# Between two layers: the order of normalisation, copies and gate products, and two more PSUM banks for the gates

## The chip, the cores and the metric

The kernel runs on one core of a Trainium2 chip. A core has a matrix engine (TensorE, PE in the profile, with its weight loads as PEld), a vector engine (VectorE, DVE), a scalar engine (ScalarE, ACT), GpSimd (POOL) and a queue engine for transfers (SyncE, SP). Each takes its own instructions in order, and they wait for one another through semaphores. The metric is the device time of one execution in microseconds (us). Less is better.

## The reference

Two layers over 2048 tokens (4 sequences of 512) of width 256, in fp32:

```python
x = L0_attn_x
xn = _layernorm(x, axis=-1)
x = x + _L0_attn_ref(xn, ...) + _L0_ffn_ref(xn, ...)   # linear attention; 32 experts, 8 per token, and a shared one
xn = _layernorm(x, axis=-1)
x = x + _L1_attn_ref(xn, ...) + _L1_ffn_ref(xn, ...)   # gated recurrence; 8 experts, 2 per token, and a shared one
return x
```

The change lies at the second `_layernorm` and the first products of layer 1. There the shared expert's gate is `silu(h @ sh_gate_w.T)`, and the routing scores are `softmax(h @ gate_weight.T)`.

## The kernel before

The program is written out per engine, with semaphores set by hand; what stands first in an engine's function runs first on that engine. Tokens lie in 16 tiles of 128 (one token a partition); a quarter is four tiles. Layer 0 ends with 159 expert blocks whose results are added by indirect DMA into three arrays in memory (`accs`). Then comes the passage between the layers, quarter by quarter (quarters of layer 1 are numbered 4 to 7, `c` in `norm_*(c)`, `to_width(c)` and `width_out(c)`):

- VectorE adds the partial sums to `acc` (L1638 for `sum_b`, then `sum_up`, L1644, for `sum_a`), takes mean and variance (`norm_stats`, L1323 and L1326), and, once ScalarE has taken the square root, makes the factor and the shift (`norm_scale`, L1332 and L1333).
- ScalarE takes the root (`norm_std`, L1091), normalises the quarter (`norm_apply`, four instructions at L1097), and copies turned tokens from PSUM to `xn` (`width_out`, two copies at L1104).
- TensorE turns a quarter (`to_width`, eight transposes at L669, which wait for `norm_apply` of that quarter and for the copies of the quarter before), and multiplies each turned tile by the shared expert's gate weights with the 8 routing columns beside them (`gates1`, L690; `gates1(c)` counts its quarters from 0). In the trace every fp32 product stands as two records.
- A gate product lands in one PSUM bank, `gate_bank(t)`. VectorE copies its 8 routing columns (L1672), and then ScalarE takes the silu of the rest (`shared_silu`, L1117) into SBUF. Only then may the bank be written again. Layer 1 goes round banks 0 to 3, so the product of tile t waits for the silu of tile t-4.

After the 16 gate products TensorE runs the recurrence's keys and queries (`recurrence_product`, L984, banks 7 and 5), the slot sums of the routing (L701 to L705), the shared expert's remaining 16 tiles (L738, L747, L758) and, with the recurrence between them, the 39 expert blocks of layer 1.

Of the kernel before, what the change touches and what calls it, by code (L numbers as in the profile page):

```python
# [20 lines left out]
NBLK = T // BLK  # L21
NT = T // P
# [96 lines left out]


TABLE_AT = 2
EXPERTS1_AT, TABLE1_AT, DECAY_AT = 0, 1, 3


# [8 lines left out]
def build(nc, x_nat, w_attn, sh_gu0, sh_dn0, wgu0, wdn0, vecs, rows, consts, wgu1, wdn1, sh_gu1, sh_dn1, w_kq,  # L133
          w_og, out):
    with ExitStack() as ctx:
        def sem(name):
            return ctx.enter_context(nc.semaphore(name))

        banks = ctx.enter_context(nc.psum_tensor("banks", [P, 8, BLK], F32))
        bank = [banks[:, i, :] for i in range(8)]  # L140
# [213 lines left out]
        sh_silu = sem("sh_silu")  # L354
# [63 lines left out]
        def blk(c):  # L418
            return slice(c * BLK, (c + 1) * BLK)
# [8 lines left out]
        def width_bank(k):  # L428
            return bank[4 + 2 * k]
# [8 lines left out]
            return gates_a[:, t - NT, :] if t - NT < GATES_RING else gates_b[:, t - NT - GATES_RING, :]  # L438

        def gate_bank(t):  # L440
            return bank[2 * (t % 2)] if t < NT else bank[t % 4]

        def rows_of(g):
            return xb[:, g % RING, :]
# [216 lines left out]
        def _(pe):  # L661
# [21 lines left out]
            def gates1(c):  # L683
                pe.wait_ge(normed, 2 * NBLK + 2 * c + 2)
                pe.wait_ge(shared_in[1], 32)
                for t in range(NT + 4 * c, NT + 4 * c + 4):
                    if t >= NT + 4:
                        pe.wait_ge(sh_silu, t - 3)
                    for k in range(KD):
                        mm = pe.matmul(gate_bank(t)[:, 0:GATES1], xn[:, k, t % NT * P:(t % NT + 1) * P],  # L690
                                       shw1[:, k, 0:GATES1], start=k == 0, stop=k == 1)
                    mm.then_inc(sh_gate_mm, 1)
# [15 lines left out]
            def expert_row(n):  # L708
                pe.wait_ge(expert_done, n + 1)
                pe.wait_ge(sh_added, n * NT + (TABLE1_AT if n else TABLE_AT))  # L710
                if n:
                    mm = pe.matmul(bank[6][0:1, D:D + COLS1], e_col1[:], cst[:, C_ID:C_ID + COLS1],
                                   start=True, stop=True, skip_group_check=True)
                else:
                    for j, cols in enumerate((P, COLS0 - P)):
                        mm = pe.matmul(bank[6][0:1, D + j * P:D + j * P + cols], e_col[:, j, :],
                                       cst[:, C_ID:C_ID + cols], start=True, stop=True, skip_group_check=True)
                mm.then_inc(table_mm, 1)
# [56 lines left out]
            def beside_tile0(t):  # L775
                if t == TABLE_AT:
                    expert_row(0)
# [200 lines left out]
            def recurrence_product(w):  # L978
                if w == 0:
                    pe.wait_ge(normed, 4 * NBLK)  # L980
                    pe.wait_ge(kq_in, 16)
                for b in range(BATCH):
                    for k in range(KD):
                        mm = pe.matmul(bank[7 - 2 * w].rearrange("p (i s) -> p i s", s=CH), kq[:, k, w, b, :],  # L984
                                       xn[:, k, :].rearrange("p (i b s) -> p b i s", b=BATCH, s=CH)[:, b],
                                       start=b == 0 and k == 0, stop=b == BATCH - 1 and k == 1)
                mm.then_inc(kq_mm, 1)
# [5 lines left out]
            for c in range(NBLK):  # L993
                for k in range(KD):
                    to_width(NBLK + c, k)
                if c >= 1:
                    gates1(c - 1)
            gates1(NBLK - 1)
            recurrence_product(0)
            recurrence_product(1)  # L1000
            slot_sums(1)
# [82 lines left out]
        def _(act):  # L1084
# [3 lines left out]
            def norm_std(c):  # L1088
                tiles = slice(4 * (c % NBLK), 4 * (c % NBLK) + 4)
                act.wait_ge(var_done, c + 1)  # L1090
                v.activation(rstd[:, tiles], mean_var[:, tiles, 1], ACT.Sqrt, bias=eps).then_inc(std_done, 1)  # L1091

            def norm_apply(c):
                act.wait_ge(rstd_done, c + 1)
                at = 4 * (c % NBLK)
                for t in range(at, at + 4):
                    last = v.activation(tok[:, t, :], acc[:, t, :], ACT.Identity, bias=nmr[:, t:t + 1],  # L1097
                                        scale=rstd[:, t:t + 1])
                last.then_inc(nat_normed, 1)

            def width_out(c):
                for k in range(KD):
                    act.wait_ge(width_tp, 2 * c + k + 1)
                    v.copy(xn[:, k, blk(c % NBLK)], width_bank(k)).then_inc(normed, 1)  # L1104
# [6 lines left out]
            def shared_silu(t):  # L1111
                act.wait_ge(sh_gate_mm, t + 1)
                if 2 <= t < NT:
                    act.wait_ge(sh_hid, t - 1)
                if t >= NT:
                    act.wait_ge(logits_out, t - NT + 1)
                v.activation(silu_of(t), gate_bank(t)[:, 0:SHARED], ACT.Silu).then_inc(sh_silu, 1)  # L1117
# [109 lines left out]
                rows_by_chunk(sum_b, accs[2], slice(4 * q, 4 * q + 4), sums_b[q])  # L1227
            norm_std(NBLK)
            for c in range(NBLK, 2 * NBLK):
                if c + 1 < 2 * NBLK:  # L1230
                    norm_std(c + 1)
                norm_apply(c)
                if c > NBLK:
                    width_out(c - 1)
            for c in range(NBLK):
                for t in range(NT + 4 * c, NT + 4 * c + 4):
                    shared_silu(t)
                if c == 0:
                    width_out(2 * NBLK - 1)
            act.wait_ge(score_done, 3)  # L1240
            v.activation(pick1[:], score1[:], ACT.Exp).then_inc(softmax_exp, 1)
            act.wait_ge(kq_mm, 1)
# [66 lines left out]
        def _(dve):  # L1309
# [3 lines left out]
            def link(ins):  # L1313
                links[0] += 1
                ins.then_inc(chain, 1)
                dve.wait_ge(chain, links[0])

            def norm_stats(c):
                tiles = range(4 * (c % NBLK), 4 * (c % NBLK) + 4)
                if c < NBLK:  # L1320
                    dve.wait_ge(x_in[c], 16)
                for t in tiles:
                    last = v.bn_stats(bn[:, t, :], acc[:, t, :])  # L1323
                link(last)
                for t in tiles:
                    last = v.bn_aggr(mean_var[:, t, :], bn[:, t, :])  # L1326
                last.then_inc(var_done, 1)

            def norm_scale(c):
                dve.wait_ge(std_done, c + 1)  # L1330
                tiles = slice(4 * (c % NBLK), 4 * (c % NBLK) + 4)
                link(v.reciprocal(rstd[:, tiles], rstd[:, tiles]))  # L1332
                v.scalar_tensor_tensor(out=nmr[:, tiles], in0=mean_var[:, tiles, 0], scalar=-1.0, in1=rstd[:, tiles],  # L1333
                                       op0=ALU.mult, op1=ALU.mult).then_inc(rstd_done, 1)
# [101 lines left out]
            def expert_table(n):  # L1436
                dve.wait_ge(table_mm, n + 1)
                cols = COLS1 if n else COLS0
                v.tensor_copy((table1 if n else table)[0:1, 0:cols], bank[6][0:1, D:D + cols]).then_inc(table_done, 1)

            def block_needs():
                dve.wait_ge(table_done, 1)
                e = table[0:1, 0:CAREFUL]
                for low in (2, 4, 6):
                    for n in range(2):
                        at = passes_[:, n]
                        if low == 2:
                            last = v.tensor_scalar(at, e, float(low + n), None, ALU.is_ge)
                        else:
                            last = v.scalar_tensor_tensor(out=at, in0=e, scalar=float(low + n), in1=at,  # L1450
                                                          op0=ALU.is_ge, op1=ALU.add)
                    link(last)
                v.tensor_scalar(need[:], passes_[:], float(PASS), float(PASS), ALU.mult, ALU.add).then_inc(needs_known, 1)
# [24 lines left out]
            def beside_tile0(t):  # L1478
                if t == TABLE_AT:
                    expert_table(0)  # L1480
                if t == TABLE_AT + 1:
                    block_needs()
# [158 lines left out]
            def sum_up(c):  # L1641
                tiles = slice(4 * c, 4 * c + 4)
                dve.wait_ge(sums_a[c], 16)
                link(v.tensor_tensor(acc[:, tiles], acc[:, tiles], sum_a[:, tiles], ALU.add))  # L1644
                norm_stats(NBLK + c)

            for c in range(NBLK):
                sum_up(c)
                if c >= 1:
                    norm_scale(NBLK + c - 1)  # L1650
            norm_scale(2 * NBLK - 1)
            v.memset(tot1[:], 0.0).then_inc(summed, 1)

            def group_order(gr):
# [281 lines left out]
```

## Time and profile before

| | us |
|---|---|
| median of 3 runs | 940.5 |
| lowest and highest run | 936.46, 940.62 |
| the profiled execution, its own time | 940.82 |
| its span, first to last instruction | 939.0 |
| TensorE busy in the span | 825.0 (88%) |
| ScalarE, VectorE, GpSimd busy | 315.1, 357.8, 490.2 |

TensorE is busy nearly throughout both layers, and idle where one layer hands over to the next: from 636 us, when its last product of layer 0 ends, to 662 us it does nothing, and in the 30 us after that it stops several times. That stretch is looked at closely below. Busy time elsewhere says nothing on this change.

### The profile page before, as it was taken

The numbers are of one execution on the slowest core, as the hardware profiler recorded it, in microseconds if no ns is written. First come the engines' busy times: TensorE is split into PE (matmuls) and PEld (weight loads), VectorE is DVE, ScalarE is ACT, GpSimd is POOL, SyncE is SP. The second block draws the span as 40 slices with busy tenths as digits, with TensorE's granted clock in tenths as the row PEclk, the third lists the DMA queues.
The fourth block names the chain that finished last, engine by engine and source line by source line (L and its number), as shares of the span: only waits on it lengthen the run. The fifth ranks groups of instructions, "written<-read, shape, count | busy, mean of one in ns | idle before, by whom it ended". The sixth has DMA issues, their size and how long they took to land.

```text
span 939.0 us, 14771 instructions
## 1 busy us (share of the span) xinstructions
PE 825.0 (88%) x3722; PEld 577.6 (62%) x3722; DVE 357.8 (38%) x1065; ACT 315.1 (34%) x846; POOL 490.2 (52%) x383
## 2 busy tenths in 40 slices
PE   2969997977699999999999999990598989999993
PEld 2726764664466666666666666660455766777772
DVE  4552226662122323323233232333445623233446
ACT  4321221112133333333333333330641133344542
POOL 4115777777537766666666656652204726433330
PEclk9999998998899999999999999995799999999997
DMA  9429998378798866666766678668401336533335
GB/s 365 185 104 373 386 321 305 114 242 237 208 225 171 143 118 110 116 112 109 118 110 114 115 182 157 105 147 252 136 0 64 114 115 102 96 64 52 41 105 190
DMA packets 76908, 148.45 MB, mean 158 GB/s; under 512 B 10375, under 2 KB 61191, under 8 KB 73991
## 3 DMA queue, kind: packets, MB, share of 16 engines
q0 software_dynamic: 36768, 54.39, 31.2%
q1 hardware_dynamic: 39487, 91.03, 30.5%
q10 hardware_dynamic: 576, 2.10, 0.7%
q8 instruction: 38, 0.62, 0.3%
q14 instruction: 39, 0.32, 0.1%
HBM read 69.51 MB, written 77.96 MB: 157 GB/s over the span
## 4 chain that ended last, share of the span: by engine, by line
PE 61%; POOL 15%; DMA 9%; issue 7%; DVE 5%; ACT 2%; SPq 0%; ACTq 0%; DVEq 0%; POOLq 0%
PE banks L916 20%; PE banks L940 15%; POOL xg L605 13%; DMA accs<-yb,xb 5%; PE banks L901 4%; PE banks L927 4%; PE banks L690 2%; PE banks L758 2%; DMA xb<-xg 2%; PE banks L783 2%; PE banks L738 2%; POOL accs L613 2%; PE banks L678 1%; PE banks L984 1%; PE banks L1052 1%
## 5 line engine op out<-in xcount | busy, mean ns | idle before, releaser
L613 POOL DMA_INDIRECT accs<-yb,xb x198 | 308.8, 1560 | 254.5 <-ACT yb L1199 193.4
L916 PE MATMUL banks<-wgu,xt 128*128 x636 | 235.4, 466 | 0.3 <-ACT xt L1185 0.3
L1610 DVE SCALAR_TENSOR_TENSOR hid<-sg,xb,banks 128x176 f32<-128x176 f32 x198 | 78.7, 398 | 358.6 <-ACT sg L1191 358.6
L605 POOL DMA_INDIRECT xg<-tok,slot_int x160 | 157.9, 987 | 99.5 <-issue 50.3
L940 PE MATMUL banks<-wd,ht 88*128 x636 | 183.5, 382 | 1.2 <-DVE ht L1603 1.2
L1185 ACT COPY xt<-banks 128x256 f32<-128x256 f32 x198 | 73.7, 372 | 245.9 <-PE banks L901 245.9
L901 PE MATMUL banks<-cst,xb 128*128 128x128 f32 x396 | 108.8, 277 | 16.9 <-DMA xb<-xg 15.4
L940 PEld LDWEIGHTS banks<-wd,ht 88*128 88x128 f32 x636 | 97.3, 193 | 41.8 <-issue 26.9
L916 PEld LDWEIGHTS banks<-wgu,xt 128*128 128x128 f32 x636 | 97.7, 193 | 40.3 <-issue 25.8
L927 PE MATMUL banks<-cst,hid 128*88 128x128 f32 x396 | 108.0, 274 | 0.0
L1199 ACT COPY yb<-banks 128x256 f32<-128x256 f32 x198 | 73.7, 372 | 84.2 <-PE banks L940 81.6
L901 PEld LDWEIGHTS banks<-cst,xb 128*128 128x128 f32 x396 | 56.2, 143 | 60.9 <-DMA xb<-xg 18.4
L1603 DVE COPY ht<-banks 88x256 f32<-88x256 f32 x198 | 83.3, 420 | 9.3 <-PE banks L927 9.3
L1191 ACT ACTIVATE sg<-banks 128x176 f32<-128x176 f32 x198 | 64.0, 323 | 2.6 <-PE banks L916 2.5
L916 PE MATMUL banks<-gu,xt 128*128 x156 | 56.8, 462 | 0.4 <-ACT xt L1185 0.4
L927 PEld LDWEIGHTS banks<-cst,hid 128*88 128x88 f32 x396 | 48.3, 122 | 11.9 <-DVE hid L1610 0.4
L669 PE MATMUL banks<-cst,tok 128*128 128x128 f32 x64 | 13.7, 387 | 42.6 <-ACT tok L1097 37.6
L758 PE MATMUL banks<-shd,sh_t 128*128 128x256 f32 x192 | 48.0, 387 | 1.1 <-ACT sh_t L1123 1.1
L940 PE MATMUL banks<-dn,ht 88*128 x156 | 44.7, 381 | 1.0 <-DVE ht L1603 0.8
L738 PE MATMUL banks<-shw,xn 128*128 128x352 f32 x128 | 45.3, 478 | 0.0
L758 PEld LDWEIGHTS banks<-shd,sh_t 128*128 128x128 f32 x192 | 37.4, 196 | 12.2 <-ACT sh_t L1123 1.6
L669 PEld LDWEIGHTS banks<-cst,tok 128*128 128x128 f32 x64 | 11.3, 205 | 44.7 <-ACT tok L1097 32.4
(216 smaller groups left out, 866.6 us busy)
## 6 DMA issues: line engine op xcount, KB each, us to landing
xb<-xg SPq DMA_DIRECT2D x198, 144.5 KB, 2.9
accs<-zeros SPq DMA_DIRECT2D x16, 544.0 KB, 10.6
xg<-blank_rows SPq DMA_DIRECT2D x7, 1156.0 KB, 17.9
wd<-in_wdn SPq DMA_DIRECT2D x4, 1408.0 KB
wgu<-in_wgu SPq DMA_DIRECT2D x1, 5280.0 KB, 18.6
accs<-yb,xb POOLq DMA_INDIRECT x198, 3.8
wgu<-in_wgu SPq DMA_DIRECT2D x9, 352.0 KB, 5.5
wgu<-in_wgu SPq DMA_DIRECT2D x1, 2816.0 KB, 26.5
```

The lines of the kernel that those rows point to most:

```text
L605: pool.indirect_dma_start(xg[n], bass.IndirectOffsetOnAxis(ap=(slot_int1 if n else slot_int)[:, t, k:k + 1], axis=0), tokw[:, t, :], None) ...
L613: pool.indirect_dma_start(accs[a], bass.IndirectOffsetOnAxis(ap=xb[:, g % RING, ROW_ID:ROW].bitcast(U32), axis=0), yb[:, g % YB_RING, :], ...
L738: mm = pe.matmul(bank[2 * (t % 2) + 1][:, 0:SHARED], xn[:, k, t % NT * P:(t % NT + 1) * P], w[:, k, :], start=k == 0, stop=k == 1)
L758: mm = pe.matmul(bank[5 + t % 2][:, 0:D], sh_t[:, t % 2, c, :], w[:, c, :], start=c == 0, stop=c == SC - 1, skip_group_check=True)
L901: mm = pe.transpose(bank[4][:, k * P:(k + 1) * P], rows_of(g)[:, k * P:(k + 1) * P], eye)
L916: mm = pe.matmul(bank[2 + g % 2][:, 0:2 * F0], xt[:, g % 2, k, :], w[:, bass.ds(expert[g], 1), k, :].rearrange("p a n -> p (a n)"), start= ...
L927: mm = pe.transpose(bank[6][0:FH, c * P:(c + 1) * P], hb_[:, g % 2, c * FH:(c + 1) * FH], eye)
L940: mm = pe.matmul(bank[7][:, 0:D], ht[:, g % 2, c, :], w, start=c == 0, stop=c == 1, skip_group_check=True)
L1185: v.copy(xt[:, g % 2].rearrange("p k n -> p (k n)"), bank[4][:, 0:D]).then_inc(xt_done, 1)
L1199: v.copy(yb[:, g % YB_RING, :], bank[7][:, 0:D]).then_inc(y_done, 1)
L1603: v.tensor_copy(ht[:, g % 2].rearrange("p c n -> p (c n)"), bank[6][0:FH, 0:D]).then_inc(ht_done, 1)
L1610: v.scalar_tensor_tensor(out=hb_[:, g % 2, :], in0=sg[:, g % 2, :], scalar=weight, in1=bank[2 + g % 2][:, F0:2 * F0], op0=ALU.mult, op1=AL ...
```

## The change

Four edits, all in the passage between the layers:

1. VectorE makes the scale of a quarter right after the next quarter's sum, ahead of the next quarter's statistics.
2. ScalarE takes the root of quarter c+1 after it has normalised quarter c, no longer ahead.
3. ScalarE runs the silu of the first four tiles ahead of the copies of quarter 6 (`2 * NBLK - 2`), and of the next four ahead of the copies of quarter 7.
4. Gate products of layer 1 go round six banks (0, 1, 2, 3, 5, 7); the product of tile t waits for the silu of tile t-6. The recurrence's products, which use banks 7 and 5, wait for the silu of the twelfth tile.

```diff
+GATE_BANKS = 0, 1, 2, 3, 5, 7
...
-            return bank[2 * (t % 2)] if t < NT else bank[t % 4]
+            return bank[2 * (t % 2)] if t < NT else bank[GATE_BANKS[(t - NT) % len(GATE_BANKS)]]
...
-                    if t >= NT + 4:
-                        pe.wait_ge(sh_silu, t - 3)
+                    if t >= NT + len(GATE_BANKS):
+                        pe.wait_ge(sh_silu, t - len(GATE_BANKS) + 1)
...
                     pe.wait_ge(kq_in, 16)
+                    pe.wait_ge(sh_silu, NT + 2 * len(GATE_BANKS))
...
             for c in range(NBLK, 2 * NBLK):
+                norm_apply(c)
                 if c + 1 < 2 * NBLK:
                     norm_std(c + 1)
-                norm_apply(c)
-                if c > NBLK:
+                if NBLK < c < 2 * NBLK - 1:
                     width_out(c - 1)
...
-                if c == 0:
-                    width_out(2 * NBLK - 1)
+                if c < 2:
+                    width_out(2 * NBLK - 2 + c)
...
-            for c in range(NBLK):
-                sum_up(c)
-                if c >= 1:
-                    norm_scale(NBLK + c - 1)
-            norm_scale(2 * NBLK - 1)
+            sum_up(0)
+            norm_stats(NBLK)
+            for c in range(NBLK):
+                if c + 1 < NBLK:
+                    sum_up(c + 1)
+                norm_scale(NBLK + c)
+                if c + 1 < NBLK:
+                    norm_stats(NBLK + c + 1)
```

VectorE, from the second quarter's sum (`sums_a1` is its semaphore) to the third's, before:

```order
L1644 TENSOR_TENSOR acc<-acc,sum_a 128x1024 [waits sums_a1]
L1323 BN_STATS bn<-acc 128x6 [waits chain]
L1323 BN_STATS bn<-acc 128x6 x3
L1326 BN_AGGR mean_var<-bn 128x2 [waits chain]
L1326 BN_AGGR mean_var<-bn 128x2 x3
L1332 RECIPROCAL rstd<-rstd 128x4 [waits std_done]
L1333 SCALAR_TENSOR_TENSOR nmr<-mean_var,rstd 128x4 [waits chain]
L1644 TENSOR_TENSOR acc<-acc,sum_a 128x1024 [waits sums_a2]
```

The same place on VectorE after the change (the diff moves the line numbers by two or four):

```order
L1646 TENSOR_TENSOR acc<-acc,sum_a 128x1024 [waits sums_a1]
L1334 RECIPROCAL rstd<-rstd 128x4 [waits std_done,chain]
L1335 SCALAR_TENSOR_TENSOR nmr<-mean_var,rstd 128x4 [waits chain]
L1325 BN_STATS bn<-acc 128x6 x4
L1328 BN_AGGR mean_var<-bn 128x2 [waits chain]
L1328 BN_AGGR mean_var<-bn 128x2 x3
L1646 TENSOR_TENSOR acc<-acc,sum_a 128x1024 [waits sums_a2]
```

The two instructions of the first quarter's scale moved ahead of the statistics and aggregates of the second quarter.

ScalarE, from the table load ahead of the first root, and around the first silus (`gates_a` is where the silus land), before:

```order
L1091 ACT_TABLE_LOAD
L1091 ACTIVATE rstd<-mean_var,cst 128x4 [waits var_done] x2
L1097 ACTIVATE tok<-acc,nmr,rstd 128x256 [waits rstd_done]
L1097 ACTIVATE tok<-acc,nmr,rstd 128x256 x3
...
L1097 ACTIVATE tok<-acc,nmr,rstd 128x256 [waits rstd_done]
L1097 ACTIVATE tok<-acc,nmr,rstd 128x256 x3
L1104 COPY xn<-banks 128x512 [waits width_tp] x2
L1117 ACT_TABLE_LOAD [waits logits_out]
L1117 ACTIVATE gates_a<-banks 128x352 [waits sh_gate_mm]
L1117 ACTIVATE gates_a<-banks 128x352 [waits logits_out,sh_gate_mm] x3
L1104 COPY xn<-banks 128x512 [waits width_tp] x2
L1117 ACTIVATE gates_a<-banks 128x352 [waits logits_out,sh_gate_mm] x7
```

ScalarE at the same two places after the change:

```order
L1093 ACT_TABLE_LOAD
L1093 ACTIVATE rstd<-mean_var,cst 128x4 [waits var_done]
L1099 ACTIVATE tok<-acc,nmr,rstd 128x256 [waits rstd_done]
L1099 ACTIVATE tok<-acc,nmr,rstd 128x256 x3
L1093 ACTIVATE rstd<-mean_var,cst 128x4 [waits var_done]
...
L1099 ACTIVATE tok<-acc,nmr,rstd 128x256 x3
L1119 ACT_TABLE_LOAD [waits logits_out]
L1119 ACTIVATE gates_a<-banks 128x352 [waits sh_gate_mm]
L1119 ACTIVATE gates_a<-banks 128x352 [waits logits_out,sh_gate_mm] x3
L1106 COPY xn<-banks 128x512 [waits width_tp] x2
L1119 ACTIVATE gates_a<-banks 128x352 [waits logits_out,sh_gate_mm] x4
L1106 COPY xn<-banks 128x512 [waits width_tp] x2
L1119 ACTIVATE gates_a<-banks 128x352 [waits logits_out,sh_gate_mm] x3
```

One root instead of two stands ahead of the first normalisation, and the last two pairs of copies follow four silus each; there is one table load for the roots and one for the silus, as before.

TensorE, the gate products of the second quarter and the turn that follows, before:

```order
L690 MATMUL banks<-shw_113,xn 128x360 [waits sh_silu,shared_in1,normed]
L690 MATMUL banks<-shw_113,xn 128x360
L690 MATMUL banks<-shw_113,xn 128x360 [waits sh_silu]
...
L690 MATMUL banks<-shw_113,xn 128x360
L669 MATMUL banks<-cst,tok 128x128 [waits normed,nat_normed]
L669 MATMUL banks<-cst,tok 128x128 x3
```

TensorE at the same place after the change:

```order
L691 MATMUL banks<-shw_113,xn 128x360 [waits shared_in1,normed]
L691 MATMUL banks<-shw_113,xn 128x360 x3
L691 MATMUL banks<-shw_113,xn 128x360 [waits sh_silu]
L691 MATMUL banks<-shw_113,xn 128x360
L691 MATMUL banks<-shw_113,xn 128x360 [waits sh_silu]
L691 MATMUL banks<-shw_113,xn 128x360
L670 MATMUL banks<-cst,tok 128x128 [waits normed,nat_normed]
L670 MATMUL banks<-cst,tok 128x128 x3
```

The products stand in the same order; the first two tiles of that quarter lost their wait for a silu.

## Rows read from the trace of the kernel before

**Rows 1.** Chain that ended last, in order of time: start, duration, what.

```profile
642.90 9.61 DMA sum_b<-accs
652.60 1.24 DVE acc L1638
```

**Rows 2.** Timeline of VectorE: start, duration, engine, line, what, count, idle before.

```profile
653.86 1.23 DVE L1644 TENSOR_TENSOR acc<-acc,sum_a 128x1024 f32<-128x1024 f32 x1
...
656.85 1.19 DVE L1644 TENSOR_TENSOR acc<-acc,sum_a 128x1024 f32<-128x1024 f32 x1
658.08 1.41 DVE L1323 BATCH_NORM_STATS2 bn<-acc 128x6 f32<-128x256 f32 x4
...
659.82 0.14 DVE L1332 RECIPROCAL rstd<-rstd 128x4 f32<-128x4 f32 x1
...
704.77 0.35 DVE L1698 TENSOR_TENSOR tok<-rep,mask 128x128 f32<-128x128 f32 x1
```

**Rows 3.** Timeline of ScalarE, from the second root on.

```profile
659.93 0.30 ACT L1091 ACTIVATE rstd<-mean_var,cst 128x4 f32<-128x4 f32 x1 [2.67 <-DVE mean_var L1326]
660.19 2.07 ACT L1097 ACTIVATE tok<-acc,nmr,rstd 128x256 f32<-128x256 f32 x4
...
665.42 1.04 ACT L1104 COPY xn<-banks 128x512 f32<-128x512 f32 x2
...
673.89 1.07 ACT L1104 COPY xn<-banks 128x512 f32<-128x512 f32 x2 [2.21 <-PE banks L669]
674.98 1.28 ACT L1117 ACT_TABLE_LOAD   x1
676.28 1.53 ACT L1117 ACTIVATE gates_a<-banks 128x352 f32<-128x352 f32 x4
682.44 1.07 ACT L1104 COPY xn<-banks 128x512 f32<-128x512 f32 x2 [4.63 <-PE banks L669]
```

**Rows 4.** Timeline of TensorE, from the first transposes of layer 1 on.

```profile
662.32 1.97 PE L669 MATMUL banks<-cst,tok 128*128 128x128 f32 x8 [26.29 <-ACT tok L1097]
666.13 1.94 PE L669 MATMUL banks<-cst,tok 128*128 128x128 f32 x8 [1.83 <-ACT xn L1104]
667.86 5.56 PE L690 MATMUL banks<-shw,xn 128*128 128x360 f32 x16
673.26 1.04 PE L669 MATMUL banks<-cst,tok 128*128 128x128 f32 x8
676.89 5.08 PE L690 MATMUL banks<-shw,xn 128*128 128x360 f32 x16 [2.59 <-ACT gates_a L1117]
681.80 1.04 PE L669 MATMUL banks<-cst,tok 128*128 128x128 f32 x8
684.02 9.92 PE L690 MATMUL banks<-shw,xn 128*128 128x360 f32 x32 [1.19 <-ACT gates_a L1117]
693.78 13.90 PE L984 MATMUL banks<-xn,kq 128*128 128x512 f32 x32
707.51 0.59 PE L701 MATMUL banks<-upto,ones 128*128 128x128 f32 x2
...
712.99 2.20 PE L738 MATMUL banks<-shw,xn 128*128 128x352 f32 x4
714.98 2.34 PE L758 MATMUL banks<-shd,sh_t 128*128 128x256 f32 x6
...
717.49 1.35 PE L738 MATMUL banks<-shw,xn 128*128 128x352 f32 x4
718.67 1.46 PE L758 MATMUL banks<-shd,sh_t 128*128 128x256 f32 x6
```

**Rows 5.** Windows: stretch, length, busy of PE, PEld, DVE, ACT, POOL, PEclk, DMA, GB/s.

```profile
668.00:669.00 1.00, 1.00 (x3) 0.53 (x2) 0.00 (x0) 1.00 (x3) 1.00 (x2) 0.51 0.71 147
669.00:670.00 1.00, 1.00 (x5) 0.64 (x4) 0.17 (x1) 1.00 (x3) 1.00 (x2) 1.00 0.59 131
...
675.00:676.00 1.00, 0.00 (x0) 0.00 (x0) 0.00 (x0) 1.00 (x1) 0.00 (x0) 1.00 0.00 0
...
714.00:716.00 2.00, 2.00 (x6) 1.30 (x5) 0.52 (x1) 0.00 (x0) 1.47 (x2) 0.50 0.35 127
```

More of the change, by code:

```diff
@@ L1644, in sum_up @@
                 link(v.tensor_tensor(acc[:, tiles], acc[:, tiles], sum_a[:, tiles], ALU.add))
-                norm_stats(NBLK + c)
+            sum_up(0)
+            norm_stats(NBLK)
             for c in range(NBLK):
-                sum_up(c)
-                if c >= 1:
-                    norm_scale(NBLK + c - 1)
-            norm_scale(2 * NBLK - 1)
+                if c + 1 < NBLK:
[3 more added lines that the diff above has]
+                    norm_stats(NBLK + c + 1)
             v.memset(tot1[:], 0.0).then_inc(summed, 1)
```

## The prediction

> **What bounds the kernel now.** I read three views in this order. First the chain that ended last, for where the passage begins: the transfer of `sum_b` runs from 642.90 to 652.51 us, and VectorE's last sum starts at 652.60 [rows 1]. The change touches nothing ahead of that. Then the timelines of VectorE, ScalarE and TensorE, row by row. TensorE waits 26.29 us for the first normalised quarter, 1.83 us for a copy, then 2.59 us and 1.19 us for silus that free its banks [rows 4]; from 684.02 to 708 us its products follow one another without a stop, so a microsecond won ahead of 684 is won at 708. Last the windows, for the granted clock: 0.51 of full speed from 668 to 669 us, 1.00 in the next microsecond [rows 5]. The rows up to about 669 are at 1.2 GHz, those after at 2.4 GHz; 1.94 us for eight transposes against 1.04 us [rows 4] is the same thing.
>
> Why the first normalisation is late: VectorE has the first quarter's root in hand before it is through with the second quarter's sum at 658.04, but it first takes that quarter's statistics (from 658.08) and makes the scale only at 659.82 [rows 2]. ScalarE starts at 660.19, behind the second root too [rows 3]. Why the later stops: the copies of quarter 6 end at 674.96, then a table load of 1.28 us, and only then the first silu, at 676.28, which frees the bank that TensorE waits for until 676.89 [rows 3, 4]. The copies of quarter 7 hold up the next silus in the same way (682.44 to 683.51; TensorE goes on at 684.02).
>
> **Term 1, the scale ahead of the statistics, the norm ahead of the next root.** The sum of the second quarter still ends at 658.04. From the reciprocal's start to the first normalisation is 0.37 us (659.82 to 660.19) [rows 2, 3], so ScalarE starts at 658.08 + 0.37 = 658.45 in place of 660.19: 1.74 us sooner. The first transposes go at 660.6 in place of 662.32. The next step is not quite as early. TensorE's second batch waits for the first copy of quarter 4, and ScalarE now does, in a row: norm 4 (to 660.5), root 5, norm 5 (its scale is ready at about 661.7, behind the third sum; 661.7 + 2.07 = 663.75), root 6 (0.30), copy (half of 1.04): 664.6. Before, the second batch started at 666.13, so 1.53 us are left, and I carry that on: the first gate product at 667.86 - 1.53 = 666.33, and the next transposes, 5.40 us behind it as before (667.86 to 673.26), at 671.73 [rows 4]. Nothing else moves on VectorE but these two short instructions; ScalarE and VectorE have no queue of transfers at this place. The later quarters give no new wait: ScalarE needs 2.07 + 0.30 + 1.04 = 3.41 us a quarter, four quarters are normalised by 670.4, and TensorE asks for the third at 671.73. Bounds of this term: nothing, if the hand-overs between root, scale and norm eat it, and 1.74.
>
> **Term 2, the stop ahead of the second quarter's gates.** Before, from the transposes at 673.26 to the next gate product at 676.89 there are 3.63 us [rows 4]. After, banks 5 and 7 are free for the first two tiles, and the third tile needs the first silu. That one runs at 670.4 + 1.28 for the table = 671.7, so the bank is free by 672.2, while TensorE comes to the third tile at about 675. No wait is left, and the gap is what eight transposes take: 1.04 us, less about 0.2 by which the following product starts ahead of the modelled end (667.86 against 666.13 + 1.94) [rows 4]: 0.84, an estimate from these rows. The term is 3.63 - 0.84 = 2.79 us. The copies of quarter 6, now behind four silus of 1.53 us together, end at 671.7 + 1.53 + 1.07 = 674.3; TensorE asks for them at 678.3. What was the cover of 2.59 us is now a margin of 4.
>
> **Term 3, the stop ahead of the third quarter's gates.** Before, 681.80 to 684.02 is 2.22 us [rows 4]; after, again 0.84. Four tiles take 4.91 us (676.89 to 681.80), so the second quarter's products start at 671.73 + 0.84 = 672.57, the last transposes at 677.48, the third quarter's products at 678.32. Tiles 9 to 12 need the silus of tiles 3 to 6, which are done by 677. The copies of quarter 7 come behind the eighth silu at 678.4 and end at 679.5; the fourth quarter asks for them at 678.3 + 4.9 = 683.2. The term is 2.22 - 0.84 = 1.38 us.
>
> **The added wait.** The recurrence's products now wait for the silu of the twelfth tile. Behind it on TensorE is everything that remains of layer 1. Eight tiles take 9.76 us (684.02 to 693.78) [rows 4], so the wait is reached at 678.32 + 9.76 = 688.08; the twelfth product ends at 683.2, and copy of the columns and silu add less than 1 us. 4 us to spare: nothing.
>
> **The sum.** 1.53 + 2.79 + 1.38 = 5.70 us, all on the path: the recurrence's products start at 688.08 in place of 693.78. Behind it nothing has a date of its own. The routing on VectorE ends at 705.12, TensorE gets to the slot sums at 707.51 [rows 2, 4]; both hang on the last gate product and move together. Against the profiled execution's own time that gives 940.82 - 5.70 = 935.1 us; it lies 0.3 above the median of the runs, so 934.8 by the median. I take 935.0.
>
> **What the clock can add or take.** Before, it rose at about 669.0, 6.7 us behind the first transposes and 2.9 us behind the second batch. With either distance it rises at 667.3 to 667.5 now, and term 1 holds. If it rises at 669.0 all the same, 1.54 us more of gate products run at half speed, and 0.77 us are lost (total 4.9). If it stays low through the first quarter's gates, those four tiles take about 9.7 us (four times 2.42, twice the 1.21 of 4.91/4) in place of 5.40, and the gain is 5.70 - 4.3 = 1.4. On the other side, behind the slot sums the clock is 0.50 from 714 to 716 [rows 5], after TensorE had stopped for some 2.7 us; the shared tile there takes 2.20 + 2.34 us, the next one 1.35 + 1.46 [rows 4]. An equal stop at 674.3 to 676.9 left the clock at 1.00 [rows 5]. So that fall may stay away when everything shifts: up to 1.73 us more, 7.4 in all. I take neither.
>
> **Rivals.**
>
> *The early part is eaten.* Either the clock rises later than I put it, or ScalarE takes VectorE's place as the late engine: root 5 now stands behind a normalisation of 2.07 us, and the scale of quarter 5 behind that root. For it: 3.41 us a quarter on ScalarE against 3.2 on VectorE (656.85 to 659.82 + 0.3). Against it: TensorE needs its third quarter only at 671.7. Either leaves terms 2 and 3 whole, less what the low clock takes: a gain of 1.4 to 4.7, 936 to 939 us.
>
> *The gain doesn't reach the end.* A transfer or an engine in layer 1 that starts at a time of its own would hold the end. The weights of layer 1's experts are the candidate, but the transfers are through by 676 (DMA share 0.00) [rows 5], and the routing and slot sums hang on the shifted products. 938 to 941 us.
>
> *The clock is lost in the gates.* Six banks in turn with short stops between bursts of products could drop the clock to 1.2 GHz. Each tile then costs 1.21 us more, so from the fifth such tile on the change loses; with all sixteen it is 5.70 - 19.4 = -13.7, 954 us. Against it: with stops of 2.59 and 1.19 us in this very place the clock was 1.00 [rows 5], and the change makes the stops shorter. The Trainium skill, "TensorE: Matmul & The Clock Gate", section "A second HAM failure mode: psum-queue depth-cycling", tells of a kernel that went round PSUM banks, idled briefly between groups of products and swung between the two clocks; by that rule this rival would be the forecast. The trace here disagrees as far as the four banks show it.
>
> **How the numbers follow.** The forecast (gain of 4.7 to 7.4) gets 0.62; the early part eaten 0.27; the gain lost on the way 0.07; the clock lost in the gates 0.04. What a measurement of this kernel can tell from no change is about 0.5%, 4.7 us: faster by more 0.62, within it 0.27 + 0.07 = 0.34, slower 0.04. The range: the forecast alone gives 940.5 - 7.4 = 933.1 to 935.8, and the runs before lie up to 4.0 under their median, so I go to 931.5 below; above, to 938.0, which takes in most of the second case and leaves out the rest, under 2 in 10.
>
> **What would show it.** In the profile after: the first normalisation about 1.7 us sooner behind the second quarter's sum, with TensorE's second batch of transposes some 1.5 us sooner; no wait of gate products for a silu; gaps of about 0.84 between transposes and gates; the recurrence's products 5.7 us sooner counted from the last sum of `sum_b`; no wait of theirs for a silu; from there the same distance to the end. It is wrong if gate products still wait, if the clock rises later than 2.9 us behind the second batch, or if the stretch from the recurrence's products to the end grows.

## The result, and the profile after

| | us |
|---|---|
| changed kernel, median of 5 runs (lowest, highest) | 930.01 (927.4, 931.53) |
| kernel before, median of 5 runs (lowest, highest) | 940.5 (936.46, 943.04) |
| ratio, with its 95% interval | 0.9893 [0.9867, 0.9918] |
| profiled execution of the changed kernel, its span | 930.73, 928.9 |

Faster by 10.5 us where 5.7 were forecast, and 1.5 us under the range. TensorE in the changed kernel, timeline of the passage (start, duration, engine, line, what, count, idle before):

```profile
654.90 1.97 PE L670 MATMUL banks<-cst,tok 128*128 128x128 f32 x8 [23.02 <-ACT tok L1099]
658.90 1.94 PE L670 MATMUL banks<-cst,tok 128*128 128x128 f32 x8 [2.04 <-ACT xn L1106]
660.64 6.88 PE L691 MATMUL banks<-shw,xn 128*128 128x360 f32 x16
667.35 1.04 PE L670 MATMUL banks<-cst,tok 128*128 128x128 f32 x8
668.22 5.01 PE L691 MATMUL banks<-shw,xn 128*128 128x360 f32 x16
673.07 1.04 PE L670 MATMUL banks<-cst,tok 128*128 128x128 f32 x8
673.94 9.85 PE L691 MATMUL banks<-shw,xn 128*128 128x360 f32 x32
683.62 13.90 PE L986 MATMUL banks<-xn,kq 128*128 128x512 f32 x32
```

Against [rows 4] the two waits of gate products for a silu are gone; from transposes to gates it is 0.87 us twice (667.35 to 668.22, 673.07 to 673.94) where it was 3.63 and 2.22. But the first quarter's gates take 6.71 us up to the next transposes (660.64 to 667.35), and took 5.40. VectorE and ScalarE at the head of the passage:

```profile
648.14 1.23 DVE L1646 TENSOR_TENSOR acc<-acc,sum_a 128x1024 f32<-128x1024 f32 x1
...
651.14 1.19 DVE L1646 TENSOR_TENSOR acc<-acc,sum_a 128x1024 f32<-128x1024 f32 x1
652.36 0.18 DVE L1334 RECIPROCAL rstd<-rstd 128x4 f32<-128x4 f32 x1
```

```profile
652.77 2.07 ACT L1099 ACTIVATE tok<-acc,nmr,rstd 128x256 f32<-128x256 f32 x4 [1.22 <-DVE nmr L1335]
...
658.20 1.04 ACT L1106 COPY xn<-banks 128x512 f32<-128x512 f32 x2
```

The first sum of `sum_a` is the last step that both kernels have alike, and I count from it. It starts at 648.14, and in [rows 2] at 653.86: 5.72 us lie ahead of everything that the change touches. From there the first normalisation starts after 4.63 us (6.33 before), and the recurrence's products after 35.48 us (39.92 before, 693.78 - 653.86); from these to the end it is 245.28 us, and was 245.22. So by these two profiles the change gives 4.44 us, and the code ahead, the same in both, 5.7. The windows show why 4.44 and not 5.70 (columns as in [rows 5]):

```profile
661.00:662.00 1.00, 1.00 (x3) 0.50 (x2) 0.37 (x3) 1.00 (x4) 0.00 (x0) 0.50 0.62 164
664.00:665.00 1.00, 1.00 (x4) 0.54 (x3) 0.00 (x0) 0.98 (x2) 1.00 (x1) 0.80 0.72 147
665.00:666.00 1.00, 1.00 (x5) 0.66 (x4) 0.17 (x1) 0.99 (x2) 1.00 (x2) 1.00 0.29 66
```

The clock rose at about 664.4, 5.5 us behind the second batch of transposes, and not 2.9 us as before. The question is what of the 10.5 us belongs to the change.

### The profile page after: what moved, and what is told of

Same layout as the page of the kernel before. It is cut to its first block, busy times and chain, and to the rows that moved or that the text cites. A ratio compares the mean times of both kernels' runs of the same rounds, so it can differ in the third digit from the quotient of the medians.

```text
span 928.9 us, 14774 instructions
## 1 busy us (share of the span) xinstructions
PE 823.3 (89%) x3722; PEld 577.4 (62%) x3722; DVE 358.9 (39%) x1065; ACT 315.2 (34%) x846; POOL 490.6 (53%) x383
## 4 chain that ended last, share of the span: by engine, by line
PE 66%; POOL 14%; DMA 8%; issue 5%; DVE 5%; ACT 2%; SPq 0%; ACTq 0%; DVEq 0%; POOLq 0%
PE banks L917 23%; PE banks L941 16%; POOL xg L606 14%; PE banks L902 4%; PE banks L928 4%; DMA accs<-yb,xb 4%; PE banks L691 2%; PE banks L759 2%; PE banks L739 2%; PE banks L784 2%; PE banks L679 2%; DMA xb<-xg 2%; PE banks L986 1%; PE banks L1054 1%; PE banks L1058 1%
```

## The experiments

In what follows the **passage** is the time from the first sum of `sum_a` to the first of the recurrence's products, and the **rest** that from there to the end.

**Both kernels again.** No edit.

> The kernel before, once more, with nothing changed. The profile of the change shows two gains: 4.4 us in the passage between the layers (from the first sum of sum_a to the recurrence's products: 39.9 before, 35.5 after) and 5.7 us ahead of it, in code that is the same. Theory A, scatter: the part ahead of the passage varies from execution to execution by some 6 us, whatever the kernel. Then this kernel's median is 937 to 943 us, its passage takes 39.9 +- 1 us in its own profile, and its first sum of sum_a lies anywhere from 648 to 655 us. Theory B, a lasting effect of the changed program on the code ahead: the first sum stays at 653 to 655 here, and the single parts of the change show which of them brings it to 648.

> The changed kernel once more. Theory A (scatter): the passage takes 35.5 +- 1 us again (first sum of sum_a to the recurrence's products), the first sum lies anywhere from 647 to 654 us, and the median comes nearer to the kernel before than 10.5 us: a gain of 4 to 8. Theory B (lasting): the first sum at 647 to 649 again and a gain of 9 to 12 us.

Before: 938.41 us (12 runs), ratio to 30 further runs of the same kernel 1.0015 [0.9991, 1.0039]; those 30 have a median of 938.02, from 933.9 to 943.17. Changed: 930.47, 0.9911 [0.9878, 0.9943]: 7.5 us, inside the 4 to 8 of theory A. But neither passage lies in the band that theory A gave it. The first sums of `sum_a`: 650.51 before and 651.56 changed, so the 5.72 us are scatter. The passage of the changed kernel is 34.18 us: its first gates take 5.42 us this time, so the clock rose about as forecast, and 39.92 - 34.18 = 5.74 is the forecast gain. The passage of the kernel before was 42.65 this time, 2.7 us longer than in its first profile, and its rest 246.84.

**Half of the change each.** First the scale and the root:

```diff
             for c in range(NBLK, 2 * NBLK):
-                if c + 1 < 2 * NBLK:
-                    norm_std(c + 1)
                 norm_apply(c)
+                if c + 1 < 2 * NBLK:
+                    norm_std(c + 1)
                 if c > NBLK:
```

and on VectorE the new order of `sum_up`, `norm_scale` and `norm_stats`. Then the other half: `GATE_BANKS` and the copies behind the silus, with the lines above as they were.

> Edits 1 and 2 alone: the scale ahead of the next statistics, the norm ahead of the next root; four banks and the old places of the copies. My prediction gave this part 1.53 us; in the profile of the change the first quarter's gates took 6.7 us in place of 5.4 as the clock rose later, which leaves 0.2. If the clock rises as late here, the way from the first sum of sum_a to the third transposes is 19.2 us (19.4 before) and the passage 39.7; if the clock rises with the work, 17.9 and 38.4. Time: theory A 936 to 942, theory B lower only if this part moves the code ahead (932 to 936).

> Edits 3 and 4 alone: copies behind the silus, six banks; scale and root in their old places. My prediction gave these 2.79 + 1.38 = 4.17 us, and the gaps from transposes to gates that the profile of the change shows (0.87 and 0.87) say 4.1. So the passage takes 35.8 us from the first sum of sum_a to the recurrence's products. Time: theory A 934 to 938, theory B 929 to 932 if this part moves the code ahead.

The first half: 937.72, 0.9992 [0.9964, 1.002]; third transposes 18.03 us behind the first sum, passage 38.55, which is what the expectation gave for a clock that rises with the work. The second half: 934.79, 0.9959 [0.9937, 0.9981]; passage 35.82, as expected. Against the 39.92 of the first profile the passages give 1.4 and 4.1 us, which add up to 5.5, near the 5.74 of both halves together. The times, 0.3 and 3.2 us, don't reach 7.5, and the 0.3 is not to be told from no change.

**Banks or copies alone.** The second half split once more: edit 4 alone, edit 3 alone.

> Edit 4 alone: six banks, copies and scale in their old places. The third tile of the second quarter needs the first silu only some 2.4 us behind the transposes, when it is done. Theory: six banks alone remove both stops, so the way from the third transposes to the recurrence's products is 16.4 us (20.5 in the kernel before with the clock up, 16.3 in the changed kernel). Rival: the copies ahead of the silus still stop TensorE at the third tile or in the third quarter, 17.5 to 20 us.

> Edit 3 alone: copies of the last two quarters behind the silus, four banks. The first silu is then done by the time the third transposes end. Theory: this edit alone removes both stops too, 16.4 us from the third transposes to the recurrence's products; edits 3 and 4 are then two ways to the same end, and either is free where the other stands. Rival: with four banks a product still waits for the silu four tiles ahead, 17.5 to 20 us.

Timelines of TensorE, six banks alone and then copies behind the silus alone:

```profile
669.22 1.04 PE L670 MATMUL banks<-cst,tok 128*128 128x128 f32 x8
670.09 5.35 PE L691 MATMUL banks<-shw,xn 128*128 128x360 f32 x16
675.28 1.04 PE L670 MATMUL banks<-cst,tok 128*128 128x128 f32 x8
676.16 9.85 PE L691 MATMUL banks<-shw,xn 128*128 128x360 f32 x32
685.84 13.90 PE L986 MATMUL banks<-xn,kq 128*128 128x512 f32 x32
```

```profile
668.90 1.04 PE L669 MATMUL banks<-cst,tok 128*128 128x128 f32 x8
669.78 5.01 PE L690 MATMUL banks<-shw,xn 128*128 128x360 f32 x16
674.62 1.04 PE L669 MATMUL banks<-cst,tok 128*128 128x128 f32 x8
675.49 9.85 PE L690 MATMUL banks<-shw,xn 128*128 128x360 f32 x32
685.17 13.90 PE L984 MATMUL banks<-xn,kq 128*128 128x512 f32 x32
```

Each removes both stops: 16.62 and 16.27 us from the third transposes to the recurrence's products, 16.27 with both. Six banks alone keep a trace of a wait (5.35 against 5.01). Edits 3 and 4 do the same work twice. (One execution each, 932.87 and 933.64; the times of single executions decide nothing here.)

**The clock, held by products that nobody reads.**

```diff
+            def hold(b, n):
+                for _ in range(n):
+                    pe.matmul(bank[b][:, 0:P], eye, eye, start=True, stop=True, skip_group_check=True)
...
                 pe.wait_ge(shared_in[1], 32)
+                hold(5, (0, 5, 2, 0)[c])
...
                 shared_up(base)
+                if base:
+                    hold(0, 5)
```

> The kernel before, with small products that nobody reads put into three stops of TensorE, to hold the clock: 5 ahead of the second quarter's gates, 2 ahead of the third's, 5 ahead of the first turn of the shared expert's tiles. They take less time than the stops. Theory: part of the gain of the change is that the clock no longer falls in the gates, and falls less often behind the slot sums; before, such falls cost 2.7 us in the gates in one profile of two and 1.4 to 3 us behind the slot sums in both. Then this kernel shows the clock at 1.00 from the first quarter's gates to the end of the first shared tile, a passage of 39.9 us and 243.9 us from the recurrence's products to the end, and its median is 1.5 to 3.5 us under the kernel before. Rival: the falls are rare and cost nothing in the median; 0 +- 1 us.

> The kernel before with products that nobody reads in its two stops in the gates alone (5 and 2); the stop behind the slot sums is left bare. Theory: the kernel before loses its clock in these stops in some executions, at 2.7 us each, and the change takes the stops away; this is what the change gained beyond its waits. Then the median is 0.7 to 2 us under the kernel before, and its profile shows the clock at 1.00 through all gates. Rival: the falls in the gates are too rare to count; 0 +- 0.7 us.

With all three stops filled the kernel before takes 934.98 us, 0.9947 [0.9922, 0.9972]: 5 us less for doing more work, above the 1.5 to 3.5 that I expected. (The 2.7 us that I had put on a fall in the gates had 1.05 us of a late rise ahead of the stop in it.) Its passage is 40.12, its rest 243.82, and the clock, the last column but two, stays up through the stop of the gates:

```profile
670.00:672.00 2.00, 2.00 (x19) 1.84 (x17) 0.17 (x1) 1.46 (x3) 0.00 (x0) 1.00 0.00 0
672.00:674.00 2.00, 0.61 (x3) 0.47 (x3) 0.00 (x0) 1.99 (x5) 0.00 (x0) 1.00 0.00 0
```

With only the stops in the gates filled: 935.45, 0.998 [0.9957, 1.0004]: 3.0 us less by the medians and 1.9 by the ratio, and the interval takes in no change. Its profile keeps the clock at 1.00 through the stops. The products fill the first one, and the second quarter's gates behind it run at the full clock:

```profile
667.93 1.28 PE L666 MATMUL banks<-cst 128*128 128x128 f32 x10
670.60 5.11 PE L695 MATMUL banks<-shw,xn 128*128 128x360 f32 x16 [1.39 <-ACT gates_a L1122]
```

In both kernels it is 20.40 us from the third transposes to the recurrence's products.

**The changed kernel, held.** Three variants. The first has `pe.wait_ge(sums_b[2], 16)` and `hold(1, 14)` ahead of the first transposes, and the five products ahead of the first turn. The second has those five alone. The third is the first with 36 products in place of 14, and 8 more between the first two batches of transposes. Beside them stands the changed kernel without products.

> The changed kernel, with TensorE kept at work: 14 products that nobody reads from the third transfer of sum_b on, and 5 in the stop ahead of the first turn of the shared expert's tiles. Theory: with the clock up before the first transposes the first quarter's gates start some 0.7 us sooner and take 4.9 us in place of 5.6 to 6.9; the third transposes start 16.7 us behind the first sum of sum_a (17.9 and 19.2 in the two profiles of the changed kernel), the passage takes 33.0 us, and from there to the end 243.9. The median is 2 to 4 us under the changed kernel, 926 to 928.5. Rival: the products delay the first transposes or don't raise the clock; then no gain, 930 to 932.

> The changed kernel with 5 products that nobody reads in the stop ahead of the first turn of the shared expert's tiles, and nothing else. Theory: the clock behind the slot sums fell in six of the eight profiles without such products, at 1.3 to 3.0 us each, and in neither with them. Then this kernel takes 243.9 us from the recurrence's products to the end, and its median is 1 to 2 us under the changed kernel of the same call. Rival: no gain, as the fall is rare in the changed kernel.

> As the kernel with 14 products ahead of the first transposes, but with 36, and 8 more between the first two batches of transposes. With 14 the clock rose, but they ended 5.7 us ahead of the transposes, and it had fallen again. Theory: the clock is at 1.00 at the first transposes and stays; the first quarter's gates take 4.9 us and start some 11.8 us behind the first sum of sum_a, the passage takes 33 us, 243.9 from there to the end; the median is 2 to 4 us under the changed kernel of the same call. Rival: the products run into the transposes and the passage doesn't get shorter than 34.

> The changed kernel again, on the same chip as the three others, to compare with them: 6 to 10 us under the kernel before; passage 34.2 to 35.5 us; from there to the end 243.9, or 245 to 247 where the clock falls behind the slot sums.

The 14 products failed: they ended at 647.87, the clock was down again by 651 and the passage was 34.29; 929.57 us. The five alone: 929.65 against 930.93 for the changed kernel without products, within their scatter. The clock didn't fall at their place, but the rest was 245.38, as the last products of the program took 1.7 us more. The changed kernel's third profile: passage 34.44, rest 245.44, and this again is due to the last products and not to the slot sums. Here are two groups of them, from the third profile and then from the second, whose rest was 243.96:

```profile
913.18 1.02 PE L1032 MATMUL banks<-tok,ke 128*128 128x256 f32 x2 [1.14 <-DVE sc L1756]
...
915.71 1.56 PE L1054 MATMUL banks<-og,xn 128*128 128x256 f32 x4
```

```profile
911.25 0.67 PE L1032 MATMUL banks<-tok,ke 128*128 128x256 f32 x2 [1.14 <-DVE sc L1756]
...
912.62 1.03 PE L1054 MATMUL banks<-og,xn 128*128 128x256 f32 x4
```

Behind the same stop of 1.14 us the clock is at 0.50 from 914 to 916 us in the third profile, and at 1.00 throughout in the second. The 36 products held, here from their run up to the first gates:

```profile
644.69 10.91 PE L667 MATMUL banks<-cst 128*128 128x128 f32 x72 [12.97 <-DMA sum_b<-accs]
655.44 1.04 PE L674 MATMUL banks<-cst,tok 128*128 128x128 f32 x8
656.31 1.95 PE L667 MATMUL banks<-cst 128*128 128x128 f32 x16
659.11 1.11 PE L674 MATMUL banks<-cst,tok 128*128 128x128 f32 x8 [0.84 <-ACT xn L1116]
660.05 5.01 PE L695 MATMUL banks<-shw,xn 128*128 128x360 f32 x16
```

The first gates start 11.70 us behind the first sum and take 4.84; passage 32.82, rest 243.83, median 927.4, ratio to the kernel before 0.9884 [0.9852, 0.9915]. By the median it is 3.5 us under the changed kernel without products (930.93), and the fastest version here; but these are six runs against seven, and their ranges overlap (925.78 to 930.39, and 928.04 to 935.11).

**Counting the falls.** Three more profiles of the kernel before and one of edits 3 and 4.

> The kernel before, one more profile, to count how often its clock falls in the gates. Theory: in about one of two or three executions the stop of 2.6 us ahead of the second quarter's gates, or that ahead of the third's, brings the clock to 0.50, and the passage takes 42 to 43 us in place of 39.9 to 41.3. Rival: the one fall seen so far was a rare event, and the passage is 39.9 to 41.3 in all four further profiles.

> As the first of these four looks: a fall of the clock in the gates in one of two or three of them, with a passage of 42 to 43 us, or in none.

> As the first of these four looks: a fall of the clock in the gates in one of two or three of them, with a passage of 42 to 43 us, or in none.

> Edits 3 and 4 alone, one more profile. Its median of 12 runs was 4.3 us above the changed kernel's, though the passages of the two profiles differ by 0.3 to 1.6 us. Theory: the rest is the code ahead of the passage and the clock behind it, which vary; the passage is 35.8 to 37.1 us (35.8 with the clock up at 2.9 us behind the second transposes, 37.1 where it rises later). Rival: the passage itself is longer in most executions, 38 us or more.

All three lost the clock in the gates, more often than I expected: passages of 41.88, 43.07 and 41.85 us (one execution each, 937.72, 942.7 and 936.08). The second of them, timeline of TensorE and windows:

```profile
671.77 1.04 PE L669 MATMUL banks<-cst,tok 128*128 128x128 f32 x8
675.40 6.77 PE L690 MATMUL banks<-shw,xn 128*128 128x360 f32 x16 [2.59 <-ACT gates_a L1117]
682.01 1.04 PE L669 MATMUL banks<-cst,tok 128*128 128x128 f32 x8
684.23 9.92 PE L690 MATMUL banks<-shw,xn 128*128 128x360 f32 x32 [1.19 <-ACT gates_a L1117]
693.99 13.90 PE L984 MATMUL banks<-xn,kq 128*128 128x512 f32 x32
```

```profile
674.00:676.00 2.00, 0.60 (x2) 0.51 (x3) 0.00 (x0) 1.99 (x5) 0.00 (x0) 0.95 0.00 0
676.00:677.00 1.00, 1.00 (x3) 0.46 (x3) 0.00 (x0) 0.33 (x1) 0.00 (x0) 0.50 0.06 16
677.00:678.00 1.00, 1.00 (x3) 0.62 (x2) 0.17 (x1) 0.00 (x0) 0.00 (x0) 0.50 0.00 0
678.00:679.00 1.00, 1.00 (x3) 0.57 (x2) 0.00 (x0) 0.00 (x0) 0.00 (x0) 0.50 0.00 0
679.00:680.00 1.00, 1.00 (x4) 0.58 (x4) 0.17 (x1) 0.00 (x0) 0.00 (x0) 0.90 0.00 0
```

The stop is the same 2.59 us as in [rows 4], but here the clock is at 0.50 from 676 to past 679, just behind it, and the second quarter's gates take 6.77 us, not 5.08. Edits 1 and 2 alone, profiled further up, have the same stop and kept the clock:

```profile
672.03 5.08 PE L690 MATMUL banks<-shw,xn 128*128 128x360 f32 x16 [2.59 <-ACT gates_a L1117]
```

So the clock fell in four of six profiles with this stop. The two that kept it are those with the shortest first quarter's gates (5.56 and 5.70 us, against 6.08 to 7.02), in which the clock had risen earliest. No run set the rise on purpose, so whether this decides it is not shown. Edits 3 and 4 alone: passage 35.89, 927.93 us in this one execution.

| | before, 5 profiles | mean | changed, 3 profiles | mean |
|---|---|---|---|---|
| first sum of `sum_a` starts at | 653.86, 650.51, 647.17, 650.92, 647.12 | 649.9 | 648.14, 651.56, 653.42 | 651.0 |
| to the third transposes | 19.40, 20.45, 19.94, 20.85, 19.92 | 20.11 | 19.21, 17.91, 18.17 | 18.43 |
| from these to the recurrence's products | 20.52, 22.20, 21.94, 22.22, 21.93 | 21.76 | 16.27, 16.27, 16.27 | 16.27 |
| rest | 245.22, 246.84, 246.85, 246.91, 245.23 | 246.2 | 245.28, 243.96, 245.44 | 244.9 |

The means give 1.68 + 5.49 + 1.3 = 8.5 us for the change. Less the 1.1 us by which the first sums start later in the changed kernel's profiles, that is the 7.4 by which the profiled executions differ in the mean (939.84 and 932.44). The medians of the two larger comparisons give 938.02 - 930.47 and 938.46 - 930.93, 7.5 us both.

The falls don't account for all that the products in three stops gave the kernel before. In the gates it is 21.76 - 20.40 = 1.36 us in the mean, and a fall behind the slot sums costs some 1.4: together 2.8 of the 5 us, near the low end of its interval. Where the other 2.2 us come from is not shown.

## Why the prediction was wrong

- **Term 1, 1.53 us: right in its steps, and in the mean by luck.** The first normalisation came 6.33 - 4.63 = 1.70 us sooner (1.74 forecast) and the second transposes 1.51 sooner (1.53), in all eight profiles to within 0.02. What follows varies by 1.3 to 1.5 us in either kernel with the rise of the clock. The forecast carried over a rise 2.9 us behind the second batch, from one profile. Read from profile slices of 1 us, it came 2.9 to 5.8 us behind it in the five profiles of the kernel before, and 5.5, 2.9 and 3.4 in the three of the changed one. So a sign that I had named for being wrong came true, and the first two profiles, with a gain of 4.44, looked like the rival of the eaten early part. That the mean is 1.68 is the chance of eight such rises.
- **Terms 2 and 3, 2.79 + 1.38 = 4.17 us: the step that failed, in its size.** The waits went as described and 16.27 us are left, where the forecast's way from 671.73 to 688.08 is 16.35. What was too small is what the stops had cost: I took it from one profile, in which the clock stayed up behind the first stop, and it measured 5.49 us in the mean. The bare waits, in that profile, are 20.52 - 16.27 = 4.25. In the other four of the five the stop also brings the clock down, at 1.4 to 1.7 us. The first profile hid this: its first sum was the latest of the five (653.86, mean 649.9), so it took about the median time although it had no fall.
- **The rival of the lost clock was put on the wrong kernel.** I asked whether six banks would lose the clock, and used the 1.00 of one window in [rows 5] to dismiss it. It was the kernel with four banks that lost it, behind its first stop, and with that stop filled it kept it in both profiles. The Trainium skill, "TensorE: Matmul & The Clock Gate", section "A second HAM failure mode: psum-queue depth-cycling", tells of a bf16 kernel that goes round PSUM banks, idles briefly and often between groups of products, and whose clock swings between its two levels. The trace agrees in part: the clock fell behind the stop of 2.59 us in four profiles of five of the kernel before and rose again within the same four tiles, it never fell behind the stop of 1.19 us, and it fell in the gates in none of the three of the changed one.
- **The clock behind the gates: left out of the sum, with 1.73 us as the bound.** Behind the slot sums it fell in all five profiles of the kernel before and in one of three of the changed kernel; never in the four profiles with products in that stop. I don't know that the change did this: six banks alone and copies alone had the fall too, while edits 3 and 4 together, and the kernel before with only its gates held, had not. A second place I hadn't seen: behind the stop of 1.14 us ahead of the last products it fell in three of the five and in one of the three. Over all 18 profiles the rest is 243.8 to 244.0 us with neither fall, 245.2 to 245.3 with the first alone (246.63 once, where the clock stayed down longer), 245.4 to 245.6 with the second alone, and 246.8 to 246.9 with both. So the 1.3 us between the means of the rest are the clock, and too few profiles to credit them to the change.
- **The added wait: nothing, right.** No product of the recurrence waited for a silu. The gain wasn't lost on the way either.
- **The base.** 940.5 was the median of a few runs; 30 runs give 938.02. Of the 10.5 us of the first comparison some 2.5 are that, though 17 other runs, beside the held kernels, gave 940.41. My lower bound allowed for the whole gain, but for little of the runs' scatter beside it, of 4 to 5 us to either side.

The misses come to 0.15 (term 1) + 1.32 (terms 2 and 3) + 1.3 (rest) + 2.5 (base) = 5.3 us; the result lay 4.8 us beyond the forecast.

What stays open: the second half's median of 934.79 lies 4.3 us over the changed kernel's 930.47, though its passages (35.82, 35.89) are only 1.2 us over the mean of 34.70. Its two profiled executions took 934.69 and 927.93 us, and their first sums start at 653.17 and 646.36: what sets them apart lies ahead of all that was edited. Whether the other runs of that half started late too is not shown.

## What to carry to other kernels

A stop of TensorE costs its wait, and in addition whatever the clock loses behind it; one profile can't price it, as the same stop took the clock down in four executions of the kernel before and left it up in one. Before a difference is put down to a change, count from the last step that both kernels have alike: here 5.7 of the 10.1 us between the first two profiles lay ahead of it and were scatter. Where two edits remove the same wait, trying each alone shows it; here the copies behind the silus were enough (16.27 us with four banks, 16.27 with both edits, one profile of that edit alone).

## What I had not expected of the hardware

Products that nobody reads made the kernel before faster, by 5 us (0.9947 [0.9922, 0.9972]), where they fill three stops. In the changed one most of them keep the clock up before the first transposes; its profile shows the passage shorter (32.82 us against 34.18 to 35.48), and the 3.5 us by the medians rest on few runs. They must reach the work that they are to help: 14 raised the clock, to 1.00, and 5.7 us of idle time undid it.
